# Four stages of one fused kernel reordered: the second attention's first projections between the expert units, and the last sixteen softmax normalisations on ScalarE

## The chip, the cores and the metric

The program runs on 1 core of one Trainium2 chip. The metric is device microseconds (us) of one execution. The engines are named as in the profile: PE is TensorE, DVE is VectorE, ACT is ScalarE, POOL is GpSimd, and SP is SyncE, which here only issues DMA transfers. The reader needs a few facts of the program form: each engine executes its own instructions in the order in which they are written, waits inside that order on semaphores, and everything behind a waiting instruction on that engine waits too.

## The reference

Two pre-norm transformer layers on x of 4 x 512 x 256 floats:

```python
x = x + attention0(layernorm(x))   # 16 query heads, 8 key/value heads of width 128, rms-normed, rotary,
                                   # causal with a window of 128
x = x + experts(layernorm(x))      # a shared expert of inner width 352 plus 16 experts of width 176,
                                   # each token goes to its 6 best experts with its softmax weights
x = x + attention1(layernorm(x))   # 16 heads of width 16, no mask, softmax over 512 keys
x = x + mlp(layernorm(x))          # 256 -> 1024 -> 256, weights rounded to {-1, 0, 1}, exact gelu
```

All products but those with ternary weights are computed at close to fp32 accuracy: a factor is split into a high part (rounded by a ScalarE copy) and a low part (the difference, by VectorE or GpSimd), and PE adds three products (`split_product`). So nearly every operand needs one ACT step and one DVE or POOL step before PE may use it.

## The kernel before

**First attention** (`attention_step`). 128 steps, one for a batch, a tile of 128 queries and one key/value group with its two query heads. The steps are a software pipeline: in step n PE projects step n, transposes the roped q and k of step n-2, computes scores of n-3, transposes probabilities of n-6 (reading `prob`, which lives in `yT`), attends n-9 and projects out n-10. The rows of `prob` are multiplied by the reciprocal of their sums. In the first `FILL_STEPS` = 16 steps ACT does it with two activations whose scale is a value per row; in the others DVE does it with one multiplication of 128x256. After the last step come `LAST_LAG` = 10 steps that only drain the pipeline.

**Rows and routing.** The token tiles are numbered q = 0 to 15, in two groups of `GT` = 8. Tiles of group 0 are transposed on PE (`turn_row`), split by ACT (`keep_row`) and DVE (`split_row`), and used for the gate logits (`logits`); PSUM banks 0 and 1 alternate. DVE then finds the six best experts (`route`, `place_tokens`), PE counts ranks (`count_ranks`), and DVE writes `index`, the place of each token in the sorted rows. `ROUTE_AT` says in which unit k each part of it stands, `RANKS_AT` where `count_ranks` stands. GpSimd scatters the rows of group 0 by `index` with 48 indirect DMAs, then group 1's. Ahead of its scatter GpSimd also has the inverse deviations and normalised rows of batches 2 and 3 (`rstd`, `rows_apply`, tensor `late_rows`) and the low parts of four experts' weights (`low_weights`, tensor `wex`). The statistics (`norm_stats`) for `rstd` come from DVE. All four batches use the same small tensors `bn_mv`, `ln_ve` and `ln_rs`.

**Units.** 158 units k: 32 of the shared expert, then 126 slots of 128 sorted rows, each with the expert that owns it. Slot j is unit 32 + j. In a unit PE does gate and up products (`gate_up`), transposes the activation of the unit before (`turn_act`), transposes the row tile of unit k+2 (`turn_row`), and does the down product of unit k-2. SP loads the row tile of slot j (`load_rows`, `yT<-xs`, a ring of three buffers; it may be issued once slot j-3 is transposed) and stores results (`store_y`, `ys<-y_out`) eight slots behind.

**Bridge to the second attention.** GpSimd gathers the results back into `x_res`: 24 indirect DMAs for each batch (`gather`), batches 0 and 1 together once group 0's slots are stored, 16 of batch 2's once all are. Then come the low parts of the projection weights and the normalised rows of batch 0. `LN1_AT` = unit 132 is where DVE starts the statistics of batch 0, `TURN1_AT` = unit 145 where PE transposes its normalised rows. At units 158 and 159, the two that only drain the unit pipeline, PE does the first two of four `project_tile` products (q and k, two tiles of eight heads); the other two and two `project_values` come behind the loop. SP then writes each split tile to DRAM in six transfers (`keep_copies`, three copies of q and three of k, 256 KB each) and reads pairs of heads back in another layout (`stack_pair`, tensors `qst` and `kst`, 256 KB each, a ring of four pairs).

**Second attention** (`pair_step`): 8 steps for each batch, one pair of heads per step, and in each of them 8 score tiles, whose row maximum DVE takes. During step 4 of batch 0 DVE takes the statistics of batch 1, and GpSimd then does `rstd` and `norm_apply` for it. GpSimd's remaining gathers are spread over the later steps. The ternary mlp closes the program.

Of the kernel before, what the change touches and what calls it, by code (L numbers as in the profile page):

```python
# [13 lines left out]
F32 = mybir.dt.float32  # L14
F32R = mybir.dt.float32r
# [22 lines left out]
FILL_STEPS = 2 * GROUPS  # L38
CHUNKS, STAGES = GROUPS + 4, 3
# [18 lines left out]
XG_RING = 3  # L58
KEPT_W = 2 * KT * 3 * D
# [34 lines left out]
def build(nc, dram, out):  # L94
    with ExitStack() as ctx:
# [19 lines left out]
        bn_mv = sb("bn_mv", [P, TT, 2])  # L115
        ln_ve = sb("ln_ve", [P, TT])
        ln_rs = sb("ln_rs", [P, TT])
# [99 lines left out]
        xnT1 = [sb(f"xnT1_{part}", [P, KT, SEQ], F32R, part_c) for part in ("hi", "lo")]  # L217

# [7 lines left out]
        qk1 = [sb(f"qk1_{part}", [P, 2, 2, SEQ], F32R, part_c) for part in ("hi", "lo")]  # L226
        qst = sb("qst", [P, STACK_RING, SEQ], F32R, part_c)
        kst = sb("kst", [P, STACK_RING, SEQ], F32R, part_c)
        v1 = sb("v1", [P, TT, HEADS1 * VW], where=part_c)
        nm1 = sb("nm1", [P, 2, TT, P], where=part_c)  # L230
# [14 lines left out]
        sb("gap_d", [P, 8192], where=part_d)  # L245
# [88 lines left out]

        def with_older(m):

            return m // STEPS * OLDER_STEPS + max(m % STEPS - GROUPS + 1, 0)
# [27 lines left out]
        stores_of = lambda g, s: len([i for i in range(FIRST_SLOT[g] + PLACES[g]) if i % Y_RING == s])  # L365
        LINKS_BEFORE = lambda g: 2 + LINKS * g
# [10 lines left out]
        TURN1_AT = LN1_AT + 13  # L377
# [31 lines left out]
        def _(sp):  # L409
# [79 lines left out]
            for j in range(SLOTS + 8):  # L489
                if j < SLOTS:  # L490
                    load_rows(j)
                if j >= 8:
                    store_y(j - 8)
                if j == SLOTS - 60:
                    sp.wait_ge(y_used, SHARED_UNITS)
                    sp.dma_start(wqk1[1][:].rearrange("p c f -> p (c f)").bitcast(F32), heads_raw[:, 0:2 * KT * D]).then_inc(wqk1_loaded, 16)
                    sp.dma_start(wv1[1][:].rearrange("p c f -> p (c f)").bitcast(F32), heads_raw[:, 2 * KT * D:]).then_inc(wv1_loaded, 16)
                    sp.dma_start(wo1[:], dram["wo1"]).then_inc(c_rest_loaded, 16)
# [53 lines left out]
        def _(pool):  # L552
# [124 lines left out]
            for n in range(LAST_LAG):  # L677
# [6 lines left out]
                if n == 6:  # L684
                    rstd(2)
# [1596 lines left out]
```

## Time and profile before

| | us |
|---|---|
| runs of the kernel before | 1388.25, 1392.24, 1394.64 (median 1392.24) |
| profiled execution, its own time | 1393.14 |
| its span, first to last instruction | 1391.4 |
| PE busy / DVE / ACT / POOL in the span | 1261.1 / 1057.4 / 800.8 / 769.3 |

The busy numbers are sums over stages with different limits. The stages in the profile, by time from the start of the span: first attention until about 592, rows and routing until 624, shared-expert units until 685, expert slots from 695 to 977, the bridge until 998, second attention and mlp until the end.

### The profile page before, as it was taken

How to read it: one execution, taken by the hardware profiler on the slowest of the kernel's cores; microseconds unless marked ns; L12 is line 12 of the kernel's file. 1: busy time of each engine (PE TensorE's matmuls, PEld its weight loads, DVE VectorE, ACT ScalarE, POOL GpSimd, SP SyncE). 2: the span in 40 equal slices, each digit the busy share in tenths (PEclk: the TensorE clock that was granted, in tenths of full speed). 3: DMA queues.
4: the chain of work that ended last, by engine and by line, in shares of the span. 5: the costliest groups of instructions: out<-in, count | busy, mean ns of one | idle time of the engine just before them, and what ended most of it. 6: DMA issues, size and time to landing. Idle time of an engine off the chain costs nothing.

```text
span 1391.4 us, 27615 instructions
## 1 busy us (share of the span) xinstructions
PE 1261.1 (91%) x7958; PEld 1017.3 (73%) x7958; DVE 1057.4 (76%) x3034; ACT 800.8 (58%) x2273; POOL 769.3 (55%) x906
## 2 busy tenths in 40 slices
PE   4799999999999999968699999999577689999898
PEld 3588988998899889768688899999333244444477
DVE  6889999999999999868567666666364557788455
ACT  3765566556555655546455666665144466766655
POOL 5766666665676566767606605882617574324121
PEclk9999999999999999969999999999766899999999
DMA  5299710000000000343236748993734665332001
GB/s 180 79 343 282 226 48 2 1 2 1 1 1 1 1 2 1 110 180 137 105 92 208 231 133 201 199 201 114 175 94 99 144 151 144 118 117 66 0 20 42
DMA packets 98930, 148.00 MB, mean 106 GB/s; under 512 B 10244, under 2 KB 76164, under 8 KB 98308
## 3 DMA queue, kind: packets, MB, share of 16 engines
q1 hardware_dynamic: 79604, 118.02, 26.8%
q0 software_dynamic: 19184, 28.23, 9.9%
q8 instruction: 72, 1.18, 0.4%
q14 instruction: 70, 0.57, 0.1%
HBM read 101.81 MB, written 75.15 MB: 127 GB/s over the span
## 4 chain that ended last, share of the span: by engine, by line
PE 45%; POOL 18%; DVE 14%; issue 7%; DMA 4%; ACT 3%; SPq 1%; DVEq 0%; POOLq 0%; ACTq 0%
POOL x_res L672 6%; PE ps L2021 4%; POOL xs L662 4%; PE ps L2060 3%; PE ps L1689 3%; PE ps L1776 3%; PE ps L1691 3%; PE ps L1690 3%; PE ps L1732 3%; POOL rope L604 2%; PE ps L2156 2%; DVE ssum L975 2%; POOL rms L602 2%; PE ps L2179 2%; DVE qkn L964 2%
## 5 line engine op out<-in xcount | busy, mean ns | idle before, releaser
L1252 DVE TENSOR_REDUCE nm<-ps 128x1 f32<-128x512 f32 x256 | 166.1, 684 | 101.8 <-PE ps L2021 101.2
L672 POOL DMA_INDIRECT x_res<-ys,index x96 | 149.0, 1552 | 86.7 <-DMA ys<-y_out 52.4
L1609 ACT ACTIVATE pT<-ps 128x512 f32<-128x512 f32 x256 | 143.2, 598 | 89.9 <-PE ps L2034 88.4
L2021 PE MATMUL ps<-kst,qst 64*128 64x512 f32 x256 | 108.9, 503 | 32.4 <-DMA kst<-copies 30.9
L1073 DVE SCALAR_TENSOR_TENSOR act_in<-ps,w_col,sg 128x176 f32<-128x176 f32 x252 | 72.5, 329 | 85.4 <-ACT sg L1516 85.0
L1689 PE MATMUL ps<-wqkv_lo,xnT_hi 128*128 128x512 f32 x256 | 126.4, 494 | 8.3 <-DVE xnT_lo L878 3.0
L604 POOL TENSOR_TENSOR rope<-rope 128x384 f32<-128x384 f32 x128 | 132.7, 1037 | 0.0
L2021 PEld LDWEIGHTS ps<-kst,qst 64*128 64x128 f32 x256 | 45.8, 206 | 104.8 <-DVE nm L1252 43.3
L1776 PE MATMUL ps<-qkT 128*128 128x128 f32 x896 | 121.6, 276 | 0.1
L600 POOL TENSOR_TENSOR msq<-ssum,eps_sum 128x3 f32<-128x3 f32 x128 | 25.2, 197 | 171.1 <-DVE ssum L975 171.1
L2034 PE MATMUL ps<-qsm,kst 64*128 64x512 f32 x256 | 113.1, 499 | 5.3 <-ACT pT L1609 4.8
L602 POOL TENSOR_TENSOR rms<-msq,minus_half 128x3 f32<-128x3 f32 x128 | 110.5, 863 | 10.0
L1431 ACT ACTIVATE rope<-ps 128x384 f32<-128x384 f32 x128 | 62.8, 491 | 84.4 <-PE ps L1691 84.0
L1776 PEld LDWEIGHTS ps<-qkT 128*128 128x128 f32 x896 | 110.6, 192 | 0.9 <-issue 0.4
L1416 ACT ACTIVATE probT<-ps 128x256 f32<-128x256 f32 x128 | 49.3, 385 | 106.7 <-PE ps L1805 80.7
L662 POOL DMA_INDIRECT xs<-late_rows,index x72 | 73.4, 1019 | 65.4 <-DVE index L1170 43.8
L1464 ACT ACTIVATE yT<-ps,nmax 128x128 f32<-128x128 f32 x256 | 92.6, 375 | 25.8 <-DVE nmax L955 25.5
L1516 ACT ACTIVATE sg<-ps 128x176 f32<-128x176 f32 x158 | 50.2, 318 | 93.7 <-PE ps L1864 92.1
L939 DVE TENSOR_TENSOR yT<-yT,rsums 128x256 f32<-128x256 f32 x112 | 102.2, 912 | 2.6
L1691 PE MATMUL ps<-wqkv_hi,xnT_hi 128*128 128x512 f32 x256 | 102.9, 402 | 0.0
L1690 PE MATMUL ps<-wqkv_hi,xnT_lo 128*128 128x512 f32 x256 | 102.4, 400 | 0.0
L1732 PE MATMUL ps<-parted,v 128*128 128x256 f32 x384 | 99.3, 381 | 2.0 <-POOL parted L590 1.6
(283 smaller groups left out, 4186.4 us busy)
## 6 DMA issues: line engine op xcount, KB each, us to landing
xs<-in_c_zero SPq DMA_DIRECT2D x2, 8568.0 KB, 82.3
yT<-xs SPq DMA_DIRECT2D x126, 136.0 KB
ys<-y_out SPq DMA_DIRECT2D x126, 128.0 KB
w_raw<-in_wexp SPq DMA_DIRECT2D x1, 10944.0 KB, 37.1
wex<-w_raw SPq DMA_DIRECT2D x16, 608.0 KB, 7.4
copies<-qk_hi SPq DMA_DIRECT2D x32, 256.0 KB
qst<-copies SPq DMA_DIRECT2D x32, 256.0 KB, 2.6
kst<-copies SPq DMA_DIRECT2D x32, 256.0 KB, 3.0
```

The source lines that it names most:

```text
L602: nc.gpsimd.tensor_tensor(rms[:, s, :], msq[:, s, :], minus_half[:, 0:3], ALU.pow).then_inc(rms_ready, 1)
L604: nc.gpsimd.tensor_tensor(rope1[:, s, :], rope1[:, s, :], rope2[:, s, :], ALU.add).then_inc(rotated, 1)
L662: nc.gpsimd.indirect_dma_start(out=x_rows[g][:, :], out_offset=bass.IndirectOffsetOnAxis(ap=index[:, t, e:e + 1], axis=0), in_=rows_in(t), ...
L672: nc.gpsimd.indirect_dma_start(out=x_res[:, t, :], out_offset=None, in_=y_rows[GROUP_OF[b]][:, :], in_offset=bass.IndirectOffsetOnAxis(ap= ...
L1252: V.tensor_reduce(nm1[:, n % 2, t, col:col + 1], ps[:, 1 + s1_slot(p), :], AX.X, ALU.max, negate=True).then_inc(s1_max, 1)
L1609: A(pT1[:, u % 2, 2 * (m % 2) + h, c, :], ps[:, 4 + e % 2, :], ACT.Exp, scale=SCALE1).then_inc(p1_ready, 1)
L1689: MM(out, left[0], right[1], start=first, stop=False, skip_group_check=True)
L1690: MM(out, left[1], right[0], start=False, stop=False, skip_group_check=True)
L1691: return MM(out, left[0], right[0], start=False, stop=last, skip_group_check=True)
L1732: ins = MM(ps[:, 6, 0:2 * P], v0[:, (m if part else m - GROUPS) % V_RING, :], parted[:, r, part].rearrange("p h f -> p (h f)"), start=part ...
L1776: ins = MM(bank[:, h, part, :], qkT[:, m % K_RING, h, :], qkT[:, (m if part else m - GROUPS) % K_RING, 2, :], start=not alone(m) and h == ...
L2021: MM(ps[:, 1 + s1_slot(p), :], qst[rows, n % STACK_RING, t * P:(t + 1) * P], kst[rows, n % STACK_RING, :], start=True, stop=True).then_inc ...
```

## The change

Seven edits that hang together:

1. ACT, not DVE, normalises the last 16 of the 128 attention steps (`by_scalar`).
2. The first eight row tiles use four PSUM banks (`ROW_BANKS`), and logits run three tiles behind the transposes, not one.
3. `bn_mv`, `ln_ve` and `ln_rs` exist twice. The statistics of batch 3 move from ahead of the first `split_row` to unit 2. On GpSimd the normalised rows of batch 2 move behind the first expert's low part, those of batch 3 behind the second's.
4. Routing of group 0 stands closer together: parts 0 to 3 in unit 0, 4 to 6 in unit 1, ranks in unit 0.
5. `LN1_AT` goes from unit 132 to 122, `TURN1_AT` from 145 to 128. The four q and k tiles are projected at units 133, 135, 137 and 139, the values at 151 and 153, with their splits.
6. SP issues the twelve `keep_copies` transfers at slots 112 and 116 and the first four `stack_pair` at slots 118 to 121, inside the loop that loads rows.
7. GpSimd gathers batch 1 behind the bias of batch 0, not right behind batch 0; its memsets of `v1` and `nm1` wait for unit 143 and not for the last. Some tensors lie elsewhere so that the early ones don't cover weights that are in use.

```diff
+        def by_scalar(k):
+            return k < FILL_STEPS or k >= BATCHES * STEPS - LAST_STEPS
...
-        LN1_AT = UNITS - 26
-        ROUTE_AT = ({0: 0, 1: 1, 2: 1, 3: 1, 4: 2, 5: 3, 6: 3, 7: 5, 8: 6},
+        LN1_AT = UNITS - 36
+        ROUTE_AT = ({0: 0, 1: 0, 2: 0, 3: 0, 4: 1, 5: 1, 6: 1, 7: 4, 8: 5},
...
-        RANKS_AT = (1, 41)
+        RANKS_AT = (0, 41)
...
-        TURN1_AT = LN1_AT + 13
+        TURN1_AT = LN1_AT + 6
+        HEADS_AT = (133, 135, 137, 139)
+        VALUES_AT = (151, 153)
+        STACKS_AT = (118, 119, 120, 121)
...
             sp.wait_ge(rows_kept, 2 * 16)
-            keep_copies(0, 0)
-            stack_pair(0, 0)
-            stack_pair(0, 1)
-            keep_copies(0, 1)
+            for j in range(SLOTS + 8):
+                if j < SLOTS:
+                    load_rows(j)
+                if j >= 8:
+                    store_y(j - 8)
+                if j == 112:
+                    keep_copies(0, 0)
+                if j == 116:
+                    keep_copies(0, 1)
+                if j in STACKS_AT:
+                    stack_pair(0, STACKS_AT.index(j))
...
             low_weights(SHARES)
+            rstd(2)
+            rows_apply(2, range(TT))
+            low_weights(SHARES + LOW_BY_POOL[1])
             rstd(3)
             rows_apply(3, range(TT))
-            for e in LOW_BY_POOL[1:]:
+            for e in LOW_BY_POOL[2:]:
                 low_weights(SHARES + e)
             scatter(0)
...
             gather(0)
-            gather(1)
...
             add_bias(0)
-            pool.wait_ge(y_used, UNITS)
+            gather(1)
+            pool.wait_ge(y_used, UNITS - 15)
...
-                if valid(m) and (old or m >= FILL_STEPS):
+                if valid(m) and not by_scalar(k0 + m):
...
-            dve.wait_ge(xn_ready, 3 * TT)
-            norm_stats(3, 3)
             for q in range(GT):
                 split_row(q)
...
+                if k == 2:
+                    dve.wait_ge(xn_ready, 2 * TT)
+                    norm_stats(3, 3)
...
-                if k == UNITS:
-                    pe.wait_ge(xnT_ready, KT)
-                    pe.wait_ge(wc_split, 2)
-                    project_tile(0, 0, 0, 6, xnT1)
-                if k == UNITS + 1:
-                    project_tile(0, 0, 1, 7, xnT1)
+                if k in HEADS_AT:
+                    n = HEADS_AT.index(k)
+                    if n == 0:
+                        pe.wait_ge(xnT_ready, KT)
+                        pe.wait_ge(wc_split, 2)
+                    wait(pe, qk1_split, n - 1)
+                    project_tile(0, n // 2, n % 2, 6 + n % 2, xnT1)
+                if k in VALUES_AT:
+                    half = VALUES_AT.index(k)
+                    pe.wait_ge(qk1_split, 3 + half)
+                    project_values(0, half, 6 + half, xnT1)
```

How the instructions stand on three engines. First DVE, before, from the gate's low part to the first routing steps (`bn_st`, `bn_mv`, `ln_ve` are the statistics of batch 3, `wex` x8 the low parts of the eight row tiles, `lg` the logits, `act_in` the gated activation of unit 0):

```order
L1200 TENSOR_TENSOR gate<-lg,gate 128x2x16
L829 BN_STATS bn_st<-x_res 128x6 x4
L832 MEMSET spare 128x1
L834 BN_AGGR bn_mv<-bn_st 128x2 x4
L836 TENSOR_SCALAR ln_ve<-bn_mv 128x4
L1050 TENSOR_TENSOR wex<-ps,wex 128x256 x8
L1094 TENSOR_REDUCE lg<-ps 128x128
L1096 TENSOR_REDUCE gmax<-lg 128x8
L1098 TENSOR_TENSOR lg<-lg,gmax 128x128
L1071 TENSOR_TENSOR act_in<-ps,sg 128x176
L1071 TENSOR_TENSOR act_in<-ps,sg 128x48
L1102 TENSOR_REDUCE gsum<-gmark 128x8
```

and of the change, where these statistics stand now, behind the whole routing of group 0 (`index` is its result) and behind unit 1:

```order
L1182 MAX places<-rank 128x8 x8
L1185 TENSOR_SCALAR index<-places 128x64
L1086 TENSOR_TENSOR act_in<-ps,sg 128x176
L1086 TENSOR_TENSOR act_in<-ps,sg 128x48
L1095 TENSOR_TENSOR xnT_lo<-ps,xnT_hi 128x256
L844 BN_STATS bn_st<-x_res 128x6 x4
L847 MEMSET spare 128x1
L849 BN_AGGR bn_mv<-bn_st 128x2 x4
L851 TENSOR_SCALAR ln_ve<-bn_mv 128x4
```

So the statistics of batch 3 passed from ahead of the row tiles to behind `index`. Next GpSimd, before, from the rows of batch 2 to its first scatter (`ln_rs` is `rstd`, `late_rows` the normalised rows, each pair of `wex` one expert's low part):

```order
L563 TENSOR_TENSOR ln_rs<-ln_ve,minus_half 128x4
L641 TENSOR_SCALAR late_rows<-x_res,bn_mv,ln_rs 128x256 x4
L648 TENSOR_TENSOR wex<-wex 128x960
L651 TENSOR_TENSOR wex<-wex,w_t 64x256
L563 TENSOR_TENSOR ln_rs<-ln_ve,minus_half 128x4
L641 TENSOR_SCALAR late_rows<-x_res,bn_mv,ln_rs 128x256 x4
L648 TENSOR_TENSOR wex<-wex 128x960
L651 TENSOR_TENSOR wex<-wex,w_t 64x256
L648 TENSOR_TENSOR wex<-wex 128x960
L651 TENSOR_TENSOR wex<-wex,w_t 64x256
L648 TENSOR_TENSOR wex<-wex 128x960
L651 TENSOR_TENSOR wex<-wex,w_t 64x256
```

and of the change, the same place, up to the first scatter:

```order
L666 TENSOR_TENSOR wex<-wex,w_t 64x256
L577 TENSOR_TENSOR ln_rs<-ln_ve,minus_half 128x4
L655 TENSOR_SCALAR late_rows<-x_res,bn_mv,ln_rs 128x256 x4
L663 TENSOR_TENSOR wex<-wex 128x960
L666 TENSOR_TENSOR wex<-wex,w_t 64x256
L577 TENSOR_TENSOR ln_rs<-ln_ve,minus_half 128x4
L655 TENSOR_SCALAR late_rows<-x_res,bn_mv,ln_rs 128x256 x4
L663 TENSOR_TENSOR wex<-wex 128x960
L666 TENSOR_TENSOR wex<-wex,w_t 64x256
L663 TENSOR_TENSOR wex<-wex 128x960
L666 TENSOR_TENSOR wex<-wex,w_t 64x256
L677 DMA xs<-xn,index 8064x272 x24
```

Before, the second `ln_rs` (batch 3) has three experts' low parts behind it, and now two; both times it and all behind it stand ahead of the scatter. Last SP, in the change, from the row load of slot 112 to that of slot 113; before, row loads and stores alternate here with nothing between them:

```order
L493 DMA yT<-xs 128x272
L498 DMA ys<-y_out 128x256
L511 DMA copies<-qk_hi 8x16x512 x2
L511 DMA copies<-qk_lo 8x16x512
L511 DMA copies<-qk_hi 8x16x512
L511 DMA copies<-qk_lo 8x16x512
L511 DMA copies<-qk_hi 8x16x512
L493 DMA yT<-xs 128x272
```

Six transfers of 256 KB now stand between two row loads on the same queue, and again four slots later.

## Rows read from the trace of the kernel before

**Rows 1.** Stages: busy PE, PEld, DVE, ACT, POOL, granted clock, DMA share, GB/s

```profile
860.00:930.00 70.00, 69.87 (x501) 64.74 (x500) 46.50 (x211) 45.21 (x135) 58.41 (x39) 1.00 0.98 201
...
977.00:998.00 21.00, 6.29 (x38) 5.21 (x37) 2.81 (x5) 3.75 (x7) 17.01 (x13) 0.79 0.73 167
998.00:1010.00 12.00, 11.10 (x24) 5.32 (x24) 10.45 (x17) 3.01 (x5) 7.68 (x5) 0.50 1.00 213
...
1213.00:1219.00 6.00, 6.00 (x42) 2.84 (x39) 4.46 (x7) 3.61 (x7) 0.00 (x0) 1.00 0.52 196
```

**Rows 2.** PE in order of time: start us, us, line, tiles; idle before, releaser

```profile
694.96 0.69 PE L1830 MATMUL ps<-ident,yT 128*128 128x128 f32 x2 [9.97 <-DMA yT<-xs]
...
976.75 0.28 PE L1927 MATMUL ps<-wex,xnT_hi 128*128 x1
...
997.89 6.00 PE L2021 MATMUL ps<-kst,qst 64*128 64x512 f32 x10 [13.01 <-DMA kst<-copies]
...
1017.15 0.79 PE L2021 MATMUL ps<-kst,qst 64*128 64x512 f32 x1 [7.33 <-DMA kst<-copies]
```

**Rows 3.** POOL in order of time, ahead of the first scatter

```profile
597.74 1.04 POOL L563 TENSOR_TENSOR ln_rs<-ln_ve,minus_half 128x4 f32<-128x4 f32 x1
...
603.68 2.23 POOL L648 TENSOR_TENSOR wex<-wex 128x960 fp32r<-128x960 f32 x1
605.99 0.73 POOL L651 TENSOR_TENSOR wex<-wex,w_t 64x256 fp32r<-64x256 f32 x1
...
623.86 1.90 POOL L662 DMA_INDIRECT xs<-xn,index  x1 [7.56 <-issue]
```

**Rows 4.** DVE in order of time, from the gate to the index of group 0

```profile
594.71 1.41 DVE L829 BATCH_NORM_STATS2 bn_st<-x_res 128x6 f32<-128x256 f32 x4 [0.32 <-POOL late_rows L641]
...
606.99 0.43 DVE L1094 TENSOR_REDUCE lg<-ps 128x128 f32<-128x256 f32 x1 [1.11 <-PE ps L1877]
...
611.94 0.28 DVE L1102 TENSOR_REDUCE gsum<-gmark 128x8 f32<-128x128 f32 x1
...
622.80 0.20 DVE L1170 TENSOR_SCALAR index<-places 128x64 int32<-128x64 f32 x1
```

**Rows 5.** The normalisation on ACT, its line grouped: ns min/median/max, first and last start

```profile
L1450 ACT ACTIVATE yT<-yT,rsums x32: 385/410/414, 43.3 to 110.8; 128x128 f32<-128x128 f32 x32
```

**Rows 6.** PE, one attention step to the next: first two with ACT, then two with DVE normalising

```profile
101.86 1.03 PE L1732 MATMUL ps<-parted,v 128*128 128x256 f32 x4
...
106.25 1.03 PE L1732 MATMUL ps<-parted,v 128*128 128x256 f32 x4
...
557.76 1.07 PE L1732 MATMUL ps<-parted,v 128*128 128x256 f32 x4
...
562.20 1.03 PE L1732 MATMUL ps<-parted,v 128*128 128x256 f32 x4
```

**Rows 7.** SP queue and PE: last row load, its use, copies of a tile, first read-back

```profile
962.23 0.32 SPq L482 DMA_DIRECT2D yT<-xs  x1
...
968.21 0.38 PE L1830 MATMUL ps<-ident,yT 128*128 128x128 f32 x2
...
978.74 1.33 SPq L512 DMA_DIRECT2D copies<-qk_hi  x2
...
993.30 0.34 SPq L524 DMA_DIRECT2D qst<-copies  x1
```

**Rows 8.** SP queue in order of time: the same transfers while POOL gathers nothing

```profile
1208.96 1.21 SPq L512 DMA_DIRECT2D copies<-qk_hi  x2
...
1220.20 0.33 SPq L524 DMA_DIRECT2D qst<-copies  x1
```

**Rows 9.** POOL in order of time: first and last of 16 gathers, then batch 1

```profile
980.37 1.64 POOL L672 DMA_INDIRECT x_res<-ys,index  x1 [0.35 <-issue]
...
1012.27 1.55 POOL L672 DMA_INDIRECT x_res<-ys,index  x1 [0.30 <-issue]
...
1040.67 1.04 POOL L563 TENSOR_TENSOR ln_rs<-ln_ve,minus_half 128x4 f32<-128x4 f32 x1 [26.85 <-DVE ln_ve L836]
```

More of the change, by code:

```diff
@@ L58 @@
 XG_RING = 3
+ROW_BANKS = (0, 1, 4, 5)
 KEPT_W = 2 * KT * 3 * D
@@ L114, in build @@
         bn_st = sb("bn_st", [P, TT, 6])
-        bn_mv = sb("bn_mv", [P, TT, 2])
-        ln_ve = sb("ln_ve", [P, TT])
-        ln_rs = sb("ln_rs", [P, TT])
+        bn_mvs = [sb(f"bn_mv{i}", [P, TT, 2]) for i in range(2)]
+        ln_ves = [sb(f"ln_ve{i}", [P, TT]) for i in range(2)]
+        ln_rss = [sb(f"ln_rs{i}", [P, TT]) for i in range(2)]
+        bn_mv, ln_ve, ln_rs = bn_mvs[0], ln_ves[0], ln_rss[0]
         minus_half = sb("minus_half", [P, 16])
@@ L217, in build @@
         xnT1 = [sb(f"xnT1_{part}", [P, KT, SEQ], F32R, part_c) for part in ("hi", "lo")]
+        qk1 = [sb(f"qk1_{part}", [P, 2, 2, SEQ], F32R, part_c) for part in ("hi", "lo")]
+        qst = sb("qst", [P, STACK_RING, SEQ], F32R, part_c)
+        kst = sb("kst", [P, STACK_RING, SEQ], F32R, part_c)
+        nm1 = sb("nm1", [P, 2, TT, P], where=part_c)
+        v1 = sb("v1", [P, TT, HEADS1 * VW], where=part_c)
         wm1 = sb("wm1", [P, KT, DFF], where=part_c)
@@ L535, in _ @@
                     keep_copies(b, 0)
-                for n in range(2 if b == 0 else 0, PAIRS):
+                for n in range(STACK_RING if b == 0 else 0, PAIRS):
                     if b >= 1 and n == PAIRS_T:
@@ L1230, in _ @@
                 first_heads(k)
-            def split_tile(b, tile, which, bank=0):
-                dve.wait_ge(qk1_high, b * 4 + (2 * tile + which + 1))
-                V.tensor_tensor(qk1[1][:, tile, which, :], ps[:, bank, :], qk1[0][:, tile, which, :], ALU.subtract
-                                ).then_inc(qk1_split, 1)
-            for n in range(4):
-                split_tile(0, n // 2, n % 2, 6 + n % 2)
             def pair_step(b, n, new, old, following, places=range(2 * TT)):
@@ L1584, in _ @@
                 first_heads(k)
-            act.wait_ge(y_used, UNITS)
-            for n in range(4):
-                split_tile(0, n // 2, n % 2, 6 + n % 2, False)
-            act.wait_ge(c_consts_ready, 2)
-            for half in range(2):
-                keep_values(0, half, False, 6 + half)
             def keep_raw(b, off):
@@ L2121, in pair_step @@
                         project_out(b - 1, 1)
-            for which in range(2):
-                pe.wait_ge(qk1_split, which + 1)
-                project_tile(0, 1, which, 6 + which, xnT1)
-            for half in range(2):
-                pe.wait_ge(qk1_split, 3 + half)
-                project_values(0, half, 6 + half, xnT1)
             pe.wait_ge(act_ready, UNITS)
```

68 lines of the change are left out of this document (37 added, 31 removed).

## The prediction

> **What bounds the kernel now.** I read the stage table first, then PE in order of time for its long waits, and then, for each wait, the engine or queue that ended it. During the expert slots PE is never idle (69.87 of 70 us), at the full clock of 2.4 GHz, with the DMA engines 98% busy beside it [rows 1]. So what is put into the slots costs PE its own time, and costs the DMA engines time that they don't have. The waits that can be won lie at both ends of the slots. Ahead of them PE waits 9.97 us for the first sorted rows. Behind them, from its last down product at 976.75 (end 977.0) to the first score at 997.89, lie 20.9 us, 13.01 of them pure waiting for `kst`, and after the second pair again 7.33 us for `kst` [rows 2].
>
> What sets the start of the slots: GpSimd begins to scatter at 623.86, and PE gets its first row tile at 694.96, 71.1 us later [rows 2, 3]. GpSimd was idle for 7.56 us before it began, and DVE wrote `index` at 622.80 to 623.0 [rows 3, 4]. So now the routing on DVE is what the scatter waits for, and GpSimd arrives 7.5 us early.
>
> **The change part by part.**
>
> *Normalisation on ACT.* Each takes two activations of 0.41 us [rows 5]. PE goes from one attention step to the next in 4.39 us with ACT normalising and in 4.44 us with DVE doing so [rows 6]. PE sets the pace in both, so 16 steps gain between 0 and 0.8 us. In the drain the ACT pair stands between a copy and a transpose of PE, an estimated 0.3 us for each of about three steps, and DVE is relieved there. I take 0, bounds -1.5 and +1.5.
>
> *Rows and routing.* Before, the first low part on DVE stood behind four statistics that began at 594.71 and took about 2 us [rows 4]. With them gone and four banks, the logits come some 2 us sooner, at about 605 and not 606.99. Routing parts 1 to 3 no longer wait for the gated activation of unit 0, and parts 4 to 6 not for those of units 1 and 2: of the 16 us from 606.99 to 623.0 I count about 9.5 us as routing work on DVE and its waits for ACT and PE. `index` would be written at about 614.5, 8.5 us sooner.
>
> But the scatter stands in GpSimd's order behind the rows of batch 3, these behind their statistics, and the statistics now behind `index` and unit 1 on DVE. They begin at about 615.3 and take 2.2 us, so to 617.5. Then GpSimd still has the inverse deviation, four row tiles and one low part, which took from 597.74 to 606.72, 9.0 us, and one more low part (603.68 to 606.72, 3.0 us) [rows 3]. 617.5 + 9.0 + 3.0 = 629.5, and with 0.4 us of semaphores 629.9. The scatter begins 6.0 us later than now. Before, the same work lay behind the routing on DVE, whence the 7.56 us that GpSimd idled; that cover is gone. Bounds: +3 if routing is 3 us quicker than I count, +9 if GpSimd's operations are slowed by DVE beside them. The row tile of slot 0 follows at the same 71.1 us. PE's earlier start on the shared units buys nothing, since it ends in the same wait. **+6.0.**
>
> *Projections in the units.* The window from 977 to 998 holds two of the four tiles and both values: 6.29 us of PE in 38 instructions [rows 1]. These now stand inside the slots, as do the other two, which were there before at units 158 and 159. The end of the units moves by **+6.0**. Batch 0's gathers end at about the time when unit 122 asks for them, so I count nothing for the earlier statistics and transposes, bounds -1 and +2.
>
> *Copies between row loads.* This is the term that weighs most. PE used the last row tile at 968.21, loaded by SP at 962.23: 6.0 us from issue to use, and with two more microseconds to the load before it, a load that SP issues behind slot 112 has 8.0 us from the start of the copies. The six copies of a tile lasted from 978.74 to 993.30, 14.6 us, before their first read-back could go [rows 7]. That was beside gathers. Without gathers, late in the second attention, they lasted 11.2 us (1208.96 to 1220.20) [rows 8], and then the DMA engines showed a share of only 0.52 at 196 GB/s [rows 1], half of them busy and half idle: a copy of [8 x 16 x 512] uses half of the engines. A row load uses them all, so it must pass through the busy half.
>
> The Trainium skill says so in DMA: Bandwidth & Descriptors, "Why a DMA increments its semaphore by 16 and not by 1": a transfer goes to the largest number of engines up to 16 that divides the slowest dimension of both sides, here 8. Its section "Queues, rings and completion order" adds that each engine consumes one queue's descriptors in ring order and takes turns between queues. By that a row load on SP's queue stands behind the copies, and gathers, on another queue, take turns with them.
>
> The first six copies meet the gathers of batch 1. Slots take about 2.1 us. Slot 125 was loaded at 962.23, so slot 112 at about 934, and now, with +6.0 and the four tiles of about 1.5 us each that stand ahead of it, at about 946. Unit 122 is slot 90, which comes at about 902; four units of statistics, and about 9 us of deviation, rows and bias on GpSimd, let the gathers start at about 919. Each takes 1.55 us and 0.30 of pause [rows 9], 24 of them 44 us, so they run until about 963. Price 14.6 + 1.2 - 8.0 = 7.8 us, where 1.2 is SP's step before and PE's after. The second six come four slots and that stall later, at about 962, past the gathers: 11.2 + 1.2 - 8.0 = 4.4. The four read-backs are short and go to all engines: 0. **+12.2**, bounds 3 (only the second of these, and partly hidden) and 20 (both at 14.6, slack not regained between them, and 4 us for the read-backs).
>
> *What is removed behind the units.* Units now end at 977.0 + 6.0 + 6.0 + 12.2 = 1001.2. The first pairs' stacks have landed, so the first score follows after 0.9 us (estimate: one ACT copy), at 1002.1, and not after 20.9. That is 4.2 us later than now. From there to GpSimd's `rstd` for batch 1 it was 1040.67 - 997.89 = 42.8 us [rows 2, 9]. The wait of 7.33 falls out. PE ran the first pairs at a granted clock of 0.50, the lower level of 1.2 GHz, having stood idle before [rows 1]. Arriving without that pause, PE may keep the upper level; but DVE was busy for 10.45 of the 12 us there, so I take only 1.5 us for five pairs, bounds 0 and 4. 42.8 - 7.3 - 1.5 = 34.0, so `rstd` at 1036.1, **4.6 us sooner** than 1040.67. GpSimd's 16 gathers, 33.4 us with contention now [rows 9], start 3.4 us behind the units and at 1.85 us each end at 1034.2, just in time. If they were not, each microsecond there counts in full. Behind `rstd` all orders are the same, and so are the intervals.
>
> Sum: 1393.14 - 4.6 = 1388.5 in the profiled execution's own time. That execution lies 0.9 us above the median of the runs shown, so the forecast is 1388.
>
> **The rivals.**
>
> *Copies hide* (chance 0.27). If the row loads, being on the idle half of the engines too, are not held up by more than the slack, the copies cost 3 us and not 12.2: 1379. For it speaks that a row load has 6 us from issue to use and needs only a part of them. Against it speaks the 14.6 us for six transfers [rows 7].
>
> *GpSimd is not late* (0.13). If `index` and the statistics come early enough for the scatter to begin at or before 623.86, the 6.0 is 0 or turns to -2: 1382. Against it is the sum of GpSimd's own durations.
>
> *Copies cost more than the waits they remove* (0.15), the one that ends slower. The place is the busy half of the DMA engines from slot 112 to 121. Copies of 14.6 us twice, rows at half of a DMA share of 0.98 for ten slots of 2.1 us [rows 1], 10 us, and four read-backs of two transfers, an estimated 6 us, make 45 us, where ten slots and 6 us of slack give 27: 18 us lost. If gathers also run on, slowed, for half of the 18 us, 27 us are lost. It decides from 23 us on; at 24 the time is 1388.5 + 12 = 1400.
>
> *The change does nothing that can be measured* because gain and loss cancel is my likeliest case, with 0.45, its own range 1384 to 1395.
>
> **How the numbers follow.** This kernel's measurement tells about 0.5% (7 us) from no change. Faster needs below 1385.3: both first rivals give it, the likeliest case does not: 0.27 + 0.13 = 0.40, where the bound is 7 us under 1392.24. Slower needs above 1399.2: 0.15. Same: 0.45. The range must leave out 2 in 10: half of the slow rival, above 1397, and the lower part of the first two, where they fall together (1373), below 1376.
>
> **What would show it in the changed profile.** The scatter begins at about 630, behind a `late_rows` group that waits for DVE's `ln_ve`; `index` stands at about 614. PE's wait for slot 0 ends at about 701. Among the slots PE has new waits for `yT<-xs` at slots 113 and 117, summing to about 12 us. The waits for `kst` of 13.01 and 7.33 are gone, and the first score follows the last down product within 1 us. I am wrong if PE has no such row waits (then the time is near 1379), if the scatter begins before 624, or if the first scores still wait for `kst` or GpSimd's rows of batch 1 wait for the gathers.

## The result, and the profile after

The forecast was 1388 us, slightly faster than before. The changed kernel takes 1396.45 us in the median of 20 runs (1389.47 to 1400.58), the kernel before 1390.35 in the median of 20 (1385.67 to 1397.63). The ratio is 1.0037, with a 95% interval of 1.0023 to 1.0051, so about 5 us slower. That lies within the 0.5% that I called no measurable change, and at the upper edge of the range, but 1.5 us above the 1384 to 1395 of the likeliest case and on the other side of the old time: the prediction was wrong in its direction. The profiled execution took 1394.16 us with a span of 1392.4. One of the eight executions of rows_only below took 2028.49 us at a mean granted clock of 0.555 and is left out of its median and its ratio.

I read the changed profile in the order of the prediction's list. First GpSimd and DVE ahead of the first scatter; in these views the columns are start, duration, engine, line, operation, and in brackets the idle time before and what ended it. GpSimd, against [rows 3]:

```profile
595.45 1.05 POOL L577 TENSOR_TENSOR ln_rs<-ln_ve,minus_half 128x4 f32<-128x4 f32 x1
...
616.40 1.04 POOL L577 TENSOR_TENSOR ln_rs<-ln_ve,minus_half 128x4 f32<-128x4 f32 x1 [11.97 <-DVE ln_ve L851]
617.54 4.83 POOL L655 TENSOR_SCALAR late_rows<-x_res,bn_mv,ln_rs 128x256 f32<-128x256 f32 x4
...
628.74 1.72 POOL L677 DMA_INDIRECT xs<-xn,index  x1 [0.30 <-POOL wex L666]
```

and DVE, against [rows 4]:

```profile
604.45 0.42 DVE L1109 TENSOR_REDUCE lg<-ps 128x128 f32<-128x256 f32 x1 [2.37 <-PE ps L1895]
...
613.43 0.20 DVE L1185 TENSOR_SCALAR index<-places 128x64 int32<-128x64 f32 x1
...
614.24 1.39 DVE L844 BATCH_NORM_STATS2 bn_st<-x_res 128x6 f32<-128x256 f32 x4
```

`index` is there 9.4 us sooner than before, and GpSimd begins to scatter 4.9 us later, because it idled 11.97 us for the statistics that stand behind `index`. This is the step as predicted, with both times about 1 us sooner than forecast (613.43 and 628.74 against 614.5 and 629.9). PE's long waits, and its first score, against [rows 2]:

```profile
701.82 0.69 PE L1848 MATMUL ps<-ident,yT 128*128 128x128 f32 x2 [12.44 <-DMA yT<-xs]
...
965.78 0.69 PE L1848 MATMUL ps<-ident,yT 128*128 128x128 f32 x2 [10.12 <-DMA yT<-xs]
...
980.09 0.44 PE L1848 MATMUL ps<-ident,yT 128*128 128x128 f32 x2 [1.85 <-DMA yT<-xs]
...
1007.83 0.28 PE L1945 MATMUL ps<-wex,xnT_hi 128*128 x1
1008.63 0.93 PE L2044 MATMUL ps<-kst,qst 64*128 64x512 f32 x3 [0.52 <-issue]
```

The waits for `kst` of 13.01 and 7.33 us are gone, and the first score follows the last down product (end 1008.1) after 0.5 us. The rows of slot 0 come 6.9 us later than before, of which the scatter's start makes 4.9; from there to the rows it takes 73.1 us and no longer 71.1. But the units end at 1008.1 and not at 1001.2 as I had it: there is a new wait of 10.12 us for a row tile. SP's queue shows where it comes from:

```profile
944.81 0.32 SPq L493 DMA_DIRECT2D yT<-xs  x1
945.18 0.62 SPq L498 DMA_DIRECT2D ys<-y_out  x1
945.84 1.33 SPq L511 DMA_DIRECT2D copies<-qk_hi  x2
947.22 1.40 SPq L511 DMA_DIRECT2D copies<-qk_lo  x1
948.66 2.39 SPq L511 DMA_DIRECT2D copies<-qk_hi  x1
951.10 2.83 SPq L511 DMA_DIRECT2D copies<-qk_lo  x1
953.96 2.18 SPq L511 DMA_DIRECT2D copies<-qk_hi  x1
956.24 1.82 SPq L493 DMA_DIRECT2D yT<-xs  x1
```

SP needs 10.4 us to issue six copies, and the row load behind them goes out 11.4 us after the one before. The chain that ended last (start, duration, what) shows the same load on its way for another 9.5 us:

```profile
956.24 9.49 DMA yT<-xs
```

The price is not only the wait. Stretches (busy PE, PEld, DVE, ACT, POOL, granted clock, DMA share, GB/s):

```profile
940.00:952.00 12.00, 10.52 (x74) 9.88 (x74) 7.88 (x32) 6.49 (x20) 9.86 (x8) 1.00 0.88 168
952.00:956.00 4.00, 2.43 (x17) 1.93 (x15) 0.76 (x2) 1.67 (x5) 1.91 (x2) 1.00 0.85 153
956.00:966.00 10.00, 0.22 (x1) 0.22 (x2) 0.24 (x3) 0.08 (x1) 6.15 (x5) 0.55 0.90 193
966.00:969.00 3.00, 3.00 (x13) 3.00 (x13) 1.38 (x6) 0.77 (x2) 1.21 (x1) 0.50 0.87 199
...
980.00:985.00 5.00, 4.91 (x25) 4.85 (x26) 2.87 (x14) 2.10 (x6) 0.00 (x0) 0.66 1.01 341
```

From 940 to 966 PE idles 12.8 us in all, and when the rows are there it works at a granted clock of 0.50, the lower level of 1.2 GHz, having stood for ten microseconds. Behind the units GpSimd comes to batch 1 here, against [rows 9]:

```profile
1044.83 1.05 POOL L577 TENSOR_TENSOR ln_rs<-ln_ve,minus_half 128x4 f32<-128x4 f32 x1 [4.44 <-DVE ln_ve L851]
```

4.2 us later than before, where I forecast 4.6 us sooner. The last gather ended at 1040.4, so GpSimd was in time, with 4.4 us to spare.

### The profile page after: what moved, and what is told of

It is laid out like the page before. It is cut to its first block, busy times and chain, and to the rows that moved or that the text cites. A ratio compares the mean times of both kernels' runs of the same rounds, so it can differ in the third digit from the quotient of the medians.

```text
span 1392.4 us, 27629 instructions
## 1 busy us (share of the span) xinstructions
PE 1260.3 (91%) x7958; PEld 1016.3 (73%) x7958; DVE 1046.2 (75%) x3018; ACT 808.0 (58%) x2305; POOL 767.0 (55%) x906
## 4 chain that ended last, share of the span: by engine, by line
PE 35%; POOL 8%; DVE 5%; issue 3%; DMA 3%; ACT 2%; SPq 1%; DVEq 0%; POOLq 0%; ACTq 0%
PE ps L2044 4%; POOL xs L677 4%; PE ps L2083 4%; PE ps L1881 2%; PE ps L1880 2%; PE ps L1882 2%; PE ps L1920 2%; PE ps L2173 2%; PE ps L1848 2%; PE ps L2196 2%; DMA yT<-xs 2%; DVE nm L1268 1%; POOL x_res L687 1%; SPq L511 1%; PE ps L2057 1%
## 5 line engine op out<-in xcount | busy, mean ns | idle before, releaser
L954 DVE TENSOR_TENSOR yT<-yT,rsums 128x256 f32<-128x256 f32 x96 | 90.5, 943 | 2.5
```

## The experiments

Each kernel is compared with the kernel before on the same chip. I use four readings of each trace: slot 0's rows on PE, the last down product, the first score, and `rstd` of batch 1. The length of the slots (from PE's first row tile to the end of the last down product) is 282.1 us before and 306.3 in the changed kernel. Each trace is of one execution. In the five kernels that have neither projections nor copies among the slots (before, norm_only, rows_only, before_wide, rows4_wide) that length lies between 281.3 and 282.1 us; with the changed kernel's copies it repeats less well, 306.3 there and 303.7 in early_stats.

**early_stats**: one edit undone.

```diff
+            dve.wait_ge(xn_ready, 2 * TT)
+            norm_stats(3, 3)
             for q in range(GT):
                 split_row(q)
...
-                if k == 2:
-                    dve.wait_ge(xn_ready, 2 * TT)
-                    norm_stats(3, 3)
```

> The changed kernel with one edit undone: DVE takes the statistics of batch 3 ahead of the first row's low part again, not in unit 2; GpSimd's order stays as the change has it. By the theory that the late statistics hold GpSimd (rstd of batch 3 at 616.4 us behind 12 us of idling, first scatter at 628.7), rstd now follows the second expert's low part at about 604.5 us, GpSimd is through at 616.5, index stands at about 615.4, and the scatter begins at about 616.7. PE's 9.4 us wait in the shared units at 628.5 is gone too, since it waited for the low weights behind those rows. The first sorted rows reach PE at 688 to 690 us, not 701.8, so 12 to 13 us less in all: about 1384 against 1396.5 for the changed kernel, ratio to the kernel before 0.995. Rival: the scatter itself is slowed by other transfers or the shared units end at 689 anyway, and the start of the slots moves by less than 3 us: 1394.

Measured: 1384.47 us, ratio 0.9960 (0.9944 to 0.9976). GpSimd, then PE:

```profile
604.04 1.04 POOL L577 TENSOR_TENSOR ln_rs<-ln_ve,minus_half 128x4 f32<-128x4 f32 x1
...
618.47 1.14 POOL L677 DMA_INDIRECT xs<-xn,index  x1 [2.32 <-issue]
```

```profile
691.23 0.69 PE L1847 MATMUL ps<-ident,yT 128*128 128x128 f32 x2 [7.54 <-DMA yT<-xs]
```

Slot 0's rows come 10.6 us sooner than in the changed kernel, a little less than expected, since DVE wrote `index` at 617.40 and not at 615.4. This one move of the statistics decides whether the quicker routing is a gain of 3.7 us or a loss of 6.9.

**rows_only**: the kernel before with edits 2 to 4 alone, as the diff of the change shows them.

> The kernel before with edits 2, 3 and 4 alone: four banks, routing closer together, and the statistics and rows of batches 2 and 3 later; nothing else of the change. By the theory that the late statistics hold GpSimd's scatter, the scatter begins at about 628.7 us and not 623.9, PE gets slot 0's rows at about 701.8 and not 695.0, and nothing behind gives it back: +6.9 us, 1397, ratio 1.005. Rival: the loss before slot 0 shows only together with the other edits, or part of it is made good behind it, and the time is within 3 us of the kernel before.

Measured: 1399.79 us in the median of seven, ratio 1.0053 (1.0031 to 1.0075). The scatter begins at 628.64, PE has the rows at 700.81, 5.9 us later than before. The loss stands alone and nothing gives it back.

**norm_only**: the kernel before with edit 1 alone.

> The kernel before with edit 1 alone: ScalarE normalises the last sixteen attention steps. By my sum nothing: within 1.5 us of the kernel before (1390.35), ratio 0.999 to 1.001, the last attention step's end within 0.5 us of before. Rival: DVE was what set the pace of the last steps, and the end of the attention comes 2 us or more sooner.

Measured: 1391.37 us, ratio 1.0011 (0.9994 to 1.0027): no difference, as costed.

**behind**: edit 6 undone.

```diff
-                if j == 112:
-                    keep_copies(0, 0)
-                if j == 116:
-                    keep_copies(0, 1)
-                if j in STACKS_AT:
-                    stack_pair(0, STACKS_AT.index(j))
...
+            keep_copies(0, 0)
+            stack_pair(0, 0)
+            stack_pair(0, 1)
+            keep_copies(0, 1)
```

> The changed kernel with edit 6 alone undone: all four tiles and both values are projected among the units, but SP issues the copies and the first stacks of batch 0 behind the loop of rows and stores, as before. It tells the price of the copies among the slots from the price of the projections there. By the theory that the copies cost some 18 us of PE (15.8 us of new idling and a lower clock behind it) and the projections some 6, the units end at about 990 and not 1008.1. Then the first score waits again for kst, about 20 us behind the units, at about 1010.5, and the second pairs again 7 us: 1400 to 1406 in all, slower than both. Rival: the projections in the slots themselves cost most of the 24 us; then the units end at 1002 to 1006 and the whole takes 1415 or more.

Measured: 1401.68 us, ratio 1.0079 (1.0048 to 1.0110), as expected. PE's first row tile, its last down product and its first score:

```profile
701.35 0.69 PE L1846 MATMUL ps<-ident,yT 128*128 128x128 f32 x2 [11.25 <-DMA yT<-xs]
...
988.09 0.28 PE L1943 MATMUL ps<-wex,xnT_hi 128*128 x1
...
1009.95 5.99 PE L2042 MATMUL ps<-kst,qst 64*128 64x512 f32 x10 [21.58 <-DMA kst<-copies]
```

The slots last 287.0 us, 4.9 more than before, which is what the projections cost among them. The changed kernel's 306.3 are 19.3 more: the price of the copies (16.7 by the 303.7 of early_stats). PE in the same 40 us of both, first the changed kernel, then this one:

```profile
945.00:985.00 40.00, 23.68 (x142) 21.96 (x141) 14.14 (x59) 13.27 (x39) 17.94 (x13) 0.79 0.83 205
```

```profile
945.00:985.00 40.00, 40.00 (x294) 37.83 (x294) 23.82 (x102) 24.50 (x75) 18.24 (x13) 1.00 0.65 147
```

**act_queue**: the twelve copies issued by ScalarE.

```diff
-                if j == 112:
-                    keep_copies(0, 0)
-                if j == 116:
-                    keep_copies(0, 1)
...
+                if k in (140, 144):
+                    tile = (k - 140) // 4
+                    for which in range(2):
+                        act.wait_ge(qk1_split, 2 * tile + which + 1)
+                        for copy, part in enumerate(COPIES[which]):
+                            act.dma_start(copies[tile, which, :, copy * HD1:(copy + 1) * HD1, :],
+                                          qk1[part][:, tile, which, :].bitcast(F32)).then_inc(copies_kept[tile], 16)
```

> The changed kernel with the twelve copies of batch 0 issued by ScalarE, on its own DMA queue, in units 140 and 144, about when SP issued them; the layout is the old one. If the row loads were late because they stood behind the copies in SP's queue, PE's 10.1 us wait for the rows at slot 113 goes (below 3 us); ScalarE must then issue six transfers in a row, 4 us at least and 10 if it is held up as SP was, and PE waits for ScalarE instead: 1388 to 1400. Rival: the rows are late because the DMA engines are full, whichever queue: PE's wait for rows stays at 6 us or more.

Measured: 1393.55 us, ratio 1.0019 (1.0007 to 1.0032). ScalarE with its queue, then a row load of SP, then PE (its first transpose after the pause, and the one that uses that load's rows):

```profile
945.74 1.16 ACTq L1610 DMA_DIRECT2D copies<-qk_hi  x1
...
952.40 1.85 ACTq L1610 DMA_DIRECT2D copies<-qk_hi  x1
954.35 0.38 ACT L1544 ACTIVATE y_out<-ps 128x256 f32<-128x256 f32 x1 [8.18 <-issue]
```

```profile
957.15 0.32 SPq L493 DMA_DIRECT2D yT<-xs  x1
```

```profile
956.03 0.66 PE L1923 MATMUL ps<-ident,act_in 128*128 128x128 f32 x2 [6.79 <-DVE xnT_lo L1091]
966.12 0.44 PE L1851 MATMUL ps<-ident,yT 128*128 128x128 f32 x2 [1.21 <-DMA yT<-xs]
```

PE's wait for rows falls from 10.12 to 1.21 us, which speaks for the order in SP's queue as its cause. But the run does not show this alone. Six issues hold ScalarE for 8.5 us, PE waits 6.79 us for what ScalarE owes it, and in that time rows can land. And the load of 957.15, with no copy ahead of it in SP's queue, is in PE's hands only at 966.12, 9.0 us later, where the load behind the copies took 9.5. So SP's order explains the 10.4 us by which that load was issued late, and the copies are the likely reason why a load lands late in either queue. The Trainium skill, DMA: Bandwidth & Descriptors, "Queues, rings and completion order", says that each DMA engine takes one queue's descriptors in order and turns between queues; by that rule a load is slowed by copies in another queue too, and the 9.0 us agree. The slots last 303.7 us, no less than in early_stats, and the time lies within the 1388 to 1400 expected.

**wide**: another layout of the copies. The four rows that belong to one row of a head (three copies and a constant row) lie side by side, so the write has 128 rows at one stride, where it had 8 blocks of 16 rows. The read-backs remain contiguous, since q and k change alike.

```diff
-                        sp.dma_start(copies[tile, which, :, copy * HD1:(copy + 1) * HD1, :],
+                        sp.dma_start(copies[tile, which].rearrange("h (r c) f -> (h r) c f", c=4)[:, copy, :],
...
-                        col = 64 * h + MAX_ROW
+                        col = 64 * h + 4 * (MAX_ROW - STACK_ROWS) + 3
```

> The changed kernel with another layout of the copies in DRAM: the four rows (three copies and the constant) of one head row lie next to each other, so a copy is written as 128 rows of 2 KB at one stride and not as 8 blocks of 16 rows; the order of the 64 rows of a head changes alike in q and k, and the read-backs stay one contiguous block. By the theory that a copy uses only half of the DMA engines and that row loads queue behind it there, the six copies of a tile take some 5 to 7 us and not 10.4 to be issued at slot 112, PE's wait of 10.1 us for the rows there falls to about 3 and the second one of 1.9 us goes, and the later waits for kst (11.7 us at 1093) shrink by 3 to 5 us each batch: 1380 to 1386. Rival: what counts is the number of bytes and packets beside the gathers, not how many engines share them; then the waits stay and the time is within 3 us of the changed kernel's 1396.5.

Measured: 1381.28 us, ratio 0.9938 (0.9916 to 0.9961), within the range expected. PE:

```profile
955.79 0.44 PE L1849 MATMUL ps<-ident,yT 128*128 128x128 f32 x2 [2.14 <-DMA yT<-xs]
967.74 0.44 PE L1849 MATMUL ps<-ident,yT 128*128 128x128 f32 x2 [1.89 <-DMA yT<-xs]
...
1075.06 0.79 PE L2045 MATMUL ps<-kst,qst 64*128 64x512 f32 x1 [7.34 <-DMA kst<-copies]
```

The waits for rows fall from 10.12 and 1.85 to 2.14 and 1.89, and batch 1's wait for `kst` from 11.66 to 7.34. The slots last 292.9 us, 13.4 less than in the changed kernel.

**before_wide**: the kernel before with this layout alone.

> The kernel before with the new layout of the copies alone. If a copy of 256 KB is quicker on all engines, the bridge gets shorter (13.0 us wait for kst to about 7, 7.3 to about 4) and the 10.5 us wait of batch 1 falls by about 4 as it did in the changed kernel: 13 us in all, 1377, ratio 0.990. Against the changed kernel with this layout (1381.3) it would then be faster, and the rest of the change would be worth nothing by itself. Rival: copies beside the gathers are bound by bytes; the bridge stays and only batch 1's 4 us come: 1386.

Measured: 1371.24 us, ratio 0.9863 (0.9839 to 0.9888), 19 us faster, more than the 13 expected. SP's first copy and first read-back, against [rows 7], and PE's first score:

```profile
977.93 0.80 SPq L513 DMA_DIRECT2D copies<-qk_hi  x2
...
984.05 0.32 SPq L525 DMA_DIRECT2D qst<-copies  x1
```

```profile
989.17 6.00 PE L2022 MATMUL ps<-kst,qst 64*128 64x512 f32 x10 [5.09 <-DMA kst<-copies]
```

The six copies take 6.1 us where they took 14.6, so the first score comes 8.7 us sooner; the second wait of 7.33 falls out too. Copies late in the second attention, in the stretch that answers to the last of [rows 1]:

```profile
1187.00:1190.00 3.00, 3.00 (x21) 1.09 (x24) 2.12 (x5) 2.75 (x6) 1.28 (x1) 1.00 0.99 344
```

DMA share 0.99 at 344 GB/s, where it was 0.52 at 196. (Two read-backs issued at 1185.59 and 1185.95 may still share the start of this stretch. From 1191 to 1192, when SP had issued nothing but copies since 1186.56, the share is 1.01 at 356 GB/s.) The Trainium skill, DMA: Bandwidth & Descriptors, "Why a DMA increments its semaphore by 16 and not by 1", takes the number of engines from the slowest dimension of both sides; by that rule 128 in place of 8 gives all sixteen, and the trace agrees with these two shares.

**late_slots**: copies in the old layout, later. The text on record gives slots 121 and 125; the kernel that ran had its copies at slots 118 and 122 and the stacks at 124 to 127.

> The changed kernel with the copies of batch 0 later among the slots, in the old layout: behind the row loads of slots 121 and 125 instead of 112 and 116, the stacks at slots 127 to 131. By the theory that it is the gathers of batch 1 (until about 963 us) that make the first six copies so dear, the first set, now at about 963, costs PE 4 to 5 us and the second, with no row load behind it, at most 3; the units end at 993 to 996 and not 1008.1, the whole takes about 1383. Rival: copies ahead of a row load in SP's queue cost 10 us wherever they stand: units end at 1000 or later, 1390 or more.

Measured: 1387.49 us, ratio 0.9983 (0.9968 to 0.9998). PE waits 5.80 us for rows behind the first set (and 1.29 us for an `act_in` of DVE before that), and at most 0.62 us behind the second; the slots last 299.3 us. The units end at 1000.8, not at 993 to 996, so the expectation missed: the first set, issued from 958.25 on, still met gathers, whose last began at 961.55.

**narrow_121**: the same at slots 121 and 125, as that text has it.

> The changed kernel in the old layout, with the copies of batch 0 behind the row loads of slots 121 and 125 and the stacks at slots 127 to 130. The run late_slots had slots 118 and 122 and stacks 124 to 127, and lost 12.4 us among the slots. Here the first set meets no gather of batch 1 after 963 us, and the second has no row load behind it. If gathers and row loads behind copies make the whole price, 3 to 6 us are lost (my term for a set without gathers was 4.4), units end at 992 to 995, the time is 1381 to 1385. Rival: stores wait behind the second set and ScalarE for a result buffer, 10 us or more are lost: 1388.

Measured: 1382.53 us, ratio 0.9953 (0.9935 to 0.9970), as expected for the whole. The slots last 293.9 us, 6.9 more than without copies, a little above the 3 to 6 expected. `rstd` of batch 1 comes at 1033.25, 7.4 us sooner than before, though slot 0's rows come 6.9 us later. So at these slots the move wins 14 us (7.4 + 6.9) even with the copies in the old layout; at slots 112 and 116 it wins 2.7 (6.9 us later at slot 0, 4.2 at `rstd`).

**gather_late**: the 24 gathers of batch 1 behind the memsets.

> The changed kernel with GpSimd's 24 gathers of batch 1 behind its memsets (unit 143) and not ahead of them, so that the twelve copies at slots 112 and 116 meet no gather. Told apart is what the gathers add to the price of the copies. If a set without gathers costs what the later ones suggest, PE's wait at slot 113 falls from 10.1 us to about 5 and the slots from slot 0 to the last down product take 296 to 300 us and not 306. The gathers then end later and batch 1's statistics wait for them, so the whole is slower: 1400 or more. Rival: the wait stays near 10 us, and the gathers had no part in it.

Measured: 1393.87 us, ratio 1.0014 (0.9998 to 1.0030). PE's wait at slot 113:

```profile
958.50 0.69 PE L1848 MATMUL ps<-ident,yT 128*128 128x128 f32 x2 [3.09 <-DMA yT<-xs]
```

3.1 us and not 10.1, and 12.4 us from the first copy's issue (946.14) to this use of the row tile, not 19.9. So most of the first set's wait needs both, row loads behind it and gathers beside it. The slots last 301.4 us, 4.9 less than in the changed kernel but only 2.3 less than in early_stats, and more than the 296 to 300 expected: the gathers now run beside the last slots. My 1400 for the whole was wrong: the last of 40 gathers began at 1040.63 and `rstd` of batch 1 followed at 1041.62, which is still 3.2 us sooner than in the changed kernel.

**early_wide**: both repairs.

> The changed kernel with both repairs at once: statistics of batch 3 ahead of the row tiles again, and the copies laid out as 128 rows of one stride. The two act at different places (before slot 0, and from slot 112 on), so their gains should add: 12.0 us and 15.2 us off 1396.5 make 1369, ratio to the kernel before 0.985, range 1366 to 1373. Rival: the waits share a cause, for example the gathers that both move, and the second gain is partly gone: 1374 or more.

Measured: 1369.19 us, ratio 0.9847 (0.9827 to 0.9867). The gains add, as expected. But this is only some 2 us better than before_wide (1371.24): once copies are cheap, moving work into the units buys next to nothing where the copies still cost 7.0 us among the slots (294.0 against 287.0).

**rows4_wide**: before_wide with edits 2 and 4.

> The kernel before with the new layout of the copies and edits 2 and 4 (four banks, routing closer together), but without edit 3: the statistics of batch 3 and GpSimd's order stay as before. GpSimd is ready for the scatter at 616.3 us and index comes at about 617, so the scatter begins some 6 us sooner, and slot 0's rows come at about 690 and not 694.7: 1371.2 less 4.7, 1366.5. Rival: the scatter is slowed by transfers of the first weights when it begins sooner, as it was 2 us longer in the changed kernel, and 2 us or less are won: 1369 or more.

Measured: 1369.80 us, ratio 0.9828 (0.9804 to 0.9852). Slot 0's rows come at 691.44, 3.2 us sooner than in before_wide and not 4.7, since the way from the scatter, begun at 618.21, to the rows takes 73.2 us and not 71.3. Forecast and rival are too near each other to be told apart by the times.

**best_118 and best_121**: early_wide with the copies at later slots.

> Early statistics and the new layout as in early_wide (1369.2), with the copies of batch 0 behind the row loads of slots 118 and 122 and the stacks at slots 124 to 127. In the old layout this place cut what the copies cost among the slots from 19.4 to 12.4 us (the time from slot 0's rows to the last down product against that without copies). early_wide still loses 7.1 us so; scaled alike, 4.5 are left: 1366.6. Rival: the new layout's copies are quick enough to hide at any slot and the place no longer matters: 1369.

> As best_118, with the copies behind the row loads of slots 121 and 125 and the stacks at 127 to 130, past the last gather of batch 1 and with no row load behind the second set. If only row loads behind copies cost time, 2 us or less are lost among the slots, and the first stack has landed when the last down product ends: 1364 to 1365. Rival: the stores of results now wait behind the second set, ScalarE waits for a free result buffer, or the first score waits for kst by 2 us or more: 1367 or more.

Measured: 1365.01 us, ratio 0.9793 (0.9770 to 0.9816), and 1361.79 us, ratio 0.9789 (0.9759 to 0.9818). In best_121:

```profile
691.50 0.69 PE L1848 MATMUL ps<-ident,yT 128*128 128x128 f32 x2 [7.47 <-DMA yT<-xs]
...
977.44 0.28 PE L1945 MATMUL ps<-wex,xnT_hi 128*128 x1
...
978.24 0.93 PE L2044 MATMUL ps<-kst,qst 64*128 64x512 f32 x3 [0.52 <-issue]
```

The slots last 286.2 us, as long as with no copies in them (287.0). Both beat both kernels by about 2%; their intervals overlap, so which place is the better is told by the slots of one trace each (288.9 against 286.2) and not by the times. Both came out faster than expected (1366.6, and 1364 to 1365). And best_121 against rows4_wide, measured beside it, says what the move of projections and copies is worth once copies are cheap and stand late: 8.0 us in the medians (1361.79 against 1369.80), 8.7 at `rstd` of batch 1 (1014.39 against 1023.09).

## Why the prediction was wrong

The sum to `rstd` of batch 1, by its own terms, with what the traces of the changed kernel, of behind and of before give:

| term | forecast | measured |
|---|---|---|
| slot 0's rows later | +6.0 | +6.9 |
| projections in the units | +6.0 | +4.9 |
| copies between row loads | +12.2 | +19.3 |
| last down product to first score | -20.0 | -20.3 |
| first score to `rstd` | -8.8 | -6.6 |
| sum | -4.6 | +4.2 |

**The failed step** is "Price 14.6 + 1.2 - 8.0 = 7.8 us" for the first six copies, with the 4.4 for the second: a term of the right mechanism, 12.2 us, that measured 19.3: mis-sized by 7.1 (by 4.5 if early_stats is taken for the price of the copies). The first set cost 12.8 us of idling. From the first copy's issue to PE's use of the row tile behind it passed 19.9 us (945.84 to 965.78), not the 15.8 that I had for it. The 14.6 us from before had gathers beside the copies, but no row loads and stores in the same queue; here all three share the engines, and gather_late shows that it takes the gathers to get from 3 us of waiting to 10. The other 1 us is slack: PE idled 12.8 of the 19.9 us, so the load had 7.1 us and not 8.0. The second set cost 3.5 us in waits, about the 4.4. (Its 11.2 us were read from six copies between which SP paused from 1210.78 to 1212.02 for GpSimd's low part of k, so this price was about 1 us too high.) And I had priced waits alone: PE comes out of a wait of ten microseconds at a granted clock of 0.50. I put the remaining 3 us of the 19.3 down to that; it is a difference, and no run isolates it. My upper bound of 20 covered it. The rival "copies hide", to which I gave 0.27, fell. So did "copies cost more than the waits they remove": 19.3 us, under the 23 from which it decides, and with the projections' 4.9 still less than the 20.3 and 6.6 us won behind the units. That part of the change gained 2.7 us in the sum. What made the whole slower is the late scatter, which I had forecast.

**A second miss** is the term behind the units. "I take only 1.5 us for five pairs" for a better clock, and there was no gain but a loss: from the first score to `rstd` it took 36.2 us, and 42.8 - 7.3 would be 35.5. In early_stats, late_slots, early_wide and the two best kernels it takes 36.1 to 36.6 us as well. PE arrived at the full clock and fell back all the same:

```profile
1008.00:1010.00 2.00, 1.09 (x5) 0.53 (x4) 0.79 (x2) 0.38 (x1) 0.00 (x0) 1.00 0.37 131
1010.00:1034.00 24.00, 22.91 (x65) 11.07 (x65) 19.95 (x32) 11.05 (x19) 19.38 (x13) 0.54 0.56 96
```

**Right** were the late scatter with its cause (early_stats and rows_only show it from both sides), the normalisation at nothing (norm_only), the projections within about a microsecond, the two `kst` waits, and the gathers just in time. The scatter's term was near by some luck: 6.0 us for its start measured 4.9, and the 2.0 us that the way to the rows grew by were not in it. So was the number: it starts from 1392.24, the median of three, 1.9 us above the median of 20. The rival "GpSimd is not late" fell. Behind `rstd` I took equal intervals. The profiled spans say 350.7 us before and 347.6 after, but the same code took 350.3 in behind and 344.8 in early_stats, so one profile can't tell a gain there; the 20 runs (+5 us) go with the +4.2 at `rstd`.

What stays open: how the 4 us that the first set took beyond my 15.8 divide between the copies' own transfer and the row load's, and how much of a load's delay is its place in SP's queue and how much the busy engines, which act_queue does not separate.

The larger error was one of view. I had read that the copies use half of the engines, and took it as a reason why row loads are delayed, not as something to mend. That half-used width cost the kernel before 19 us; the change moved the transfers and left them dear. It also put them where they meet gathers and row loads: narrow_121 shows the same move worth 14 us at later slots.

## What to carry to other kernels

Before a transfer is moved off the critical path, look at the DMA share while it runs alone: at about one half, try a layout that uses all engines first. Here that alone gave 19 us, more than the 14 that hiding the dear transfers gave at the best place tried (narrow_121), and hiding the cheap ones there gave 8 more. A transfer put ahead of small loads in the same queue is priced from its first issue to the use of the load behind it, with everything that runs beside it there, and then PE's lower clock after the wait is added. When you move a transfer among others, look for the place where it meets the least: the same copies cost 19.3 us at slots 112 and 116 and 6.9 at 121 and 125. When an operation is moved behind a result that is now early, follow who else waits for the operation: here the routing won 9.4 us and the scatter lost 4.9.

## What the runs showed of the hardware

- Six copies of 256 KB take 14.6 us as 8 blocks of 16 rows and 6.1 us as 128 rows at one stride, both beside gathers; DMA share and rate late in the kernel rose from 0.52 and 196 GB/s to 0.99 and 344 GB/s.
- Issuing is not free: six copies held SP for 10.4 us beside the gathers and row loads, 6.3 without gathers (gather_late), 4.9 in the new layout (wide), and held ScalarE, which then did no activation for 8.18 us, for 8.5 (act_queue).
- A row load issued behind six copies in the same queue was in use 9.5 us later, one issued 2.9 us after the last of six copies in another queue 9.0 us later (act_queue), and one behind six copies without gathers beside 6.0 us later (gather_late).
- PE's granted clock fell to 0.50 in the first pairs although PE came from a stretch at 1.00 in which, from 1000 us on, it never paused for more than 0.62 us. It was busy for only 1.09 of the first 2 us, but for 22.91 of the next 24, while DVE took the row maxima.
